# Second pass of an attention: a start four score units later, then three products pairs per step until it has caught up

**Trace summary.** The page is one execution under the profiler, slowest core; times in us unless marked ns, Lnnn a source line. Parts: engine busy times, 40 slices in busy tenths (PEclk is TensorE's granted clock), DMA queues, the critical chain, the costliest instruction groups (busy, mean ns, idle before and its releaser), DMA issues.

```text
span 264.2 us, 5559 instructions; the slowest of 8 cores (261.9 to 264.2 us)
## 1 busy us (share of the span) xinstructions
PE 228.2 (86%) x2103; PEld 159.0 (60%) x2103; DVE 206.5 (78%) x484; ACT 145.3 (55%) x304; POOL 105.1 (40%) x105
## 2 busy tenths in 40 slices
PE   1779979888879778828999999999998999999992
PEld 0433343343334465406668778877987888889992
DVE  7786856999998498789999899978895766396553
ACT  2436746888878564994655665455432542622220
POOL 6713354000001111189999999978781001000000
PEclk9999977999999999995999999999999999999998
DMA  5889930000000000000000000000000000000000
GB/s 123 232 151 236 286 106 1 4 1 3 1 3 0 2 2 0 1 0 2 0 0 2 0 4 2 2 0 4 2 2 0 2 2 1 0 2 20 0 0 22
DMA packets 9961, 8.10 MB, mean 31 GB/s; under 512 B 3600, under 2 KB 8784, under 8 KB 9936
## 3 DMA queue, kind: packets, MB, share of 16 engines
q1 hardware_dynamic: 9504, 7.74, 11.7%
q10 hardware_dynamic: 432, 0.02, 0.1%
HBM read 7.46 MB, written 0.26 MB: 29 GB/s over the span
## 4 chain that ended last, share of the span: by engine, by line
PE 67%; DVE 9%; ACT 8%; POOL 7%; issue 3%; DMA 3%; SPq 1%; ACTq 0%; DVEq 0%
PE bank L1129 59%; PE bank L1374 4%; POOL left L540 3%; POOL left L544 2%; DMA left<-in_L_attn_W_o_u 1%; PE bank L1298 1%; ACT right L628 1%; POOL left L528 1%; POOL left L533 1%; DMA right<-NMT 1%; SPq L427 1%; DVE NM L905 1%; ACT L621 1%; ACT NMT L616 1%; DVE acc L1108 1%
## 5 line engine op out<-in xcount | busy, mean ns | idle before, releaser
L1129 PE MATMUL bank<-right 128*32 128x256 f32 (+3 forms) x496 | 53.2, 369 | 7.6 <-DMA right<-NMT 2.4
L905 DVE TENSOR_REDUCE NM<-bank 128x1 f32<-128x512 f32 x64 | 40.7, 684 | 9.5 <-PE bank L1129 9.5
L1129 PEld LDWEIGHTS bank<-right 128*32 128x32 f32 (+2 forms) x496 | 20.2, 104 | 37.0 <-issue 11.4
L628 ACT ACTIVATE right<-bank 128x512 f32<-128x512 f32 x64 | 34.5, 595 | 10.2 <-PE bank L1129 10.0
L540 POOL TENSOR_TENSOR left<-left,frec 128x1024 f32<-128x1024 f32 x16 | 30.4, 1902 | 1.1 <-DVE frec L1010 1.1
L1129 PE MATMUL bank<-right,w 128*128 128x256 f32 x128 | 30.6, 382 | 0.3 <-DVE right L1095 0.3
L722 ACT ACTIVATE right<-bank 128x256 f32<-128x256 f32 x32 | 12.2, 383 | 26.5 <-PE bank L1129 21.7
L1095 DVE TENSOR_TENSOR right<-right,bank 128x256 f32<-128x256 f32 x32 | 13.3, 420 | 15.3 <-ACT right L722 15.1
L1129 PEld LDWEIGHTS bank<-right,w 128*128 128x128 f32 x128 | 23.1, 191 | 3.2 <-DVE right L1095 0.7
L681 ACT ACTIVATE left<-left 128x1024 f32<-128x1024 f32 (+1 forms) x16 | 16.0, 1000 | 13.9 <-POOL left L533 13.9
L1033 DVE RECIPROCAL left<-left 128x128 f32<-128x128 f32 x16 | 15.0, 938 | 10.5 <-ACT left L704 10.5
(11 more groups left out here) (229 smaller groups left out, 428.7 us busy)
## 6 DMA issues: line engine op xcount, KB each, us to landing
w<-in_L_ffn_W SPq DMA_DIRECT2D x2, 1024.0 KB, 11.1
left<-in_L_attn_Wq SPq DMA_DIRECT2D x1, 512.0 KB, 5.9
left<-in_L_attn_Wk SPq DMA_DIRECT2D x1, 512.0 KB, 6.5
wv<-in_L_attn_Wv SPq DMA_DIRECT2D x1, 512.0 KB, 5.9
wo<-in_L_attn_Wo SPq DMA_DIRECT2D x8, 64.0 KB, 5.5
right<-NMT SPq DMA_DIRECT2D x32, 1.0 KB
left<-in_L_wmod SPq DMA_DIRECT2D x1, 384.0 KB, 8.2
xin<-in_L_attn_x SPq DMA_DIRECT2D x1, 256.0 KB, 3.4
```

What stands on the lines that cost most here:

```text
L628: nc.scalar.activation(PT[:, 2 * (q % 2):2 * (q % 2) + 2, x, :], bank[3 + p % 3][:, :].rearrange("p (c t) -> p c t", c=2), ACT.Exp, scale= ...
L905: nc.vector.tensor_reduce(NM[:, i, h:h + 1], bank[u % 3][:, :], AX.X, ALU.max, negate=True).then_inc(S["s1_red"], 1)
L1129: return nc.tensor.matmul(o, l, r, start=start, stop=stop)
```

**Starting point.**

| what | value |
|---|---|
| time, median of 3 runs | 266.6 us (265.52 to 267.25) |
| time of the profiled execution | 266.29 us |
| its span, slowest core (core 2) | 264.2 us |
| spans of cores 0 to 7 | 262.0, 263.0, 264.2, 263.4, 264.0, 262.5, 261.9, 262.1 us |
| mean granted clock of cores 0 to 7 | 0.982, 0.972, 0.970, 0.975, 0.970, 0.975, 0.982, 0.980 |
| busy on core 2: PE, DVE, ACT, POOL | 228.2, 206.5, 145.3, 105.1 us |
| row maximum of a unit (L905, DVE) | 64 times, 684 ns each |
| exponential of a pair (L628, ACT) | 64 times, 595 ns each |
| chain that ended last | PE 67%, DVE 9%, ACT 8%, POOL 7%, issue 3%, DMA 3% |
| the DMA of maxima in that chain | 1% of the span |

**Computes.**

```python
H, D = 16, 8                                   # heads, head size; T = 512 tokens
qkv = x @ W_qkv_v.T @ W_qkv_u.T
scores = jnp.einsum('bhtd,bhsd->bhts', q, k) * scale
attn = jax.nn.softmax(scores.astype(jnp.float32), axis=-1)
y = jnp.einsum('bhts,bhsd->bhtd', attn, v)
y = y @ W_o_v.T @ W_o_u.T
# then a 4-bit quantised gated feed-forward, a linear attention with
# softmax feature maps (16 heads of 64), and a mixture of eight experts
```

**Modification.** The loop over u takes two score units a step. Before, from u = 16 on, each step also takes two pairs of the second pass. Now pairs begin at u = 20; at u = 20, 22, 24 and 26 three pairs are taken, then two. By the end of u = 26 both orders have taken 12 pairs, and from there on the order is the same.

```diff
-S2_FROM = 16
+S2_FROM, S2_LATER = 16, 4
...
-        if u >= S2_FROM:
-            second(2)
+        if u >= S2_FROM + S2_LATER:
+            second(3 if u < S2_FROM + 3 * S2_LATER else 2)
```

**Forecast.** TensorE, VectorE and ScalarE were taken to bound by turns. Slow-clock core 2 would win 1.0 us, a full-clock core 6 nothing; core 3's span capped the gain at about 0.9 us: 265.7 us, range 264.0 to 267.2.

**After the run.** New time over old: 1.0081, so slower.

The changed kernel takes 268.37 us (median of 5 runs, 267.89 to 268.58), the kernel before 266.6 us; the ratio is 1.0081 with a 95% interval of 1.0049 to 1.0112. Forecast was 265.7 us, and the time lies above the forecast range, which ended at 267.2. Every ratio here leaves out executions in which a whole die ran slow, or whose time was more than 1.5% above the fastest of the same kernel.

A forecast was written before the change was run, and what follows sets the result against it.

The forecast's parts named there:

- The DMA wait would be filled: TensorE's 1.72 us idle after units 16 and 17, slowest core: filled by four units, not saved whole; first pair near 38.2 us.
- Removing the wait need not remove the slow clock: After the wait the clock is down, full only in the 44th microsecond; core 1 drops to 0.50 without such a wait.
- On a core with slow clock the transposes come at 46.0 us: Group 0's transposes on core 2: from 46.98 to near 46.0 us, 1.0 us won, from 6.2 us of full-speed work.
- On a core at full clock, with neither wait nor slow clock before, nothing is lost: transposes near 44.5 us: Group 0's transposes without slow clock: start near 44.5 us, against 44.63 before on core 6, where nothing is won.
- The four maxima in place of the wait: Four score units moved into the DMA wait: about 4 x 0.65 = 2.6 us of VectorE, partly overlapped; no matmul added.
- A core near 263.4 us caps the gain: Core 3, without slow clock, has a span only 0.8 us below the slowest, capping the gain at about 0.9 us.
- The slow side: thinner work puts more cores at half clock, 268 us: TensorE's thinner work in 36 to 38 us, half clock through dense catch-up: 268 us; slower by over 1% given 0.05.

**Why the prediction was wrong.**

The point of comparison in what follows is where TensorE turns the first and the second round's result by two transposes. It stands at the same place of both orders, and behind it nothing differs. All starts are from one profiled execution of each kernel.

The main cause of the slower time is the slow clock over the catch-up. On two cores of the changed kernel TensorE ran at 0.50 for 10.4 us, where no core of the kernel before did so for more than 7.0 us. Only these two turned the second round's result later (54.28 and 54.50 us) than the slowest core of before (52.96); the four with a spell of about 7 us did so at 52.42 to 52.86. With 18 matmuls of no use added, so that TensorE had less idle time and no core lost its clock there, the changed kernel took 266.01 us instead of 268.37 (ratio 1.0006 instead of 1.0081), so the spells cost it 2.0 to 2.4 us.

The second cause is the order itself, and it is why nothing was gained. The second pass starts 2 us later than a core without the DMA wait could start it (first exponential at 38.34 us instead of 36.37), and the catch-up is not free. On cores at full clock the first round's result is turned at 45.88 to 46.08 us instead of 44.55 to 44.93, and the second's 1.2 us later by the means. With matmuls of no use in both orders and the clock full on every core there, the changed order was still 0.8 us later, and 0.9 by the median core span. By the time of the slowest core this cost does not show: so filled, the two orders have ratios of 1.0006 and 0.9997, with intervals of 0.9979 to 1.0033 and 0.9951 to 1.0042.

The kernel before was itself 2.35 us behind its best on its slowest core at the first round's transposes (46.98 and 44.63 us), by the DMA wait and the slow clock together. The change took the wait away, let the slow clock strike more and longer, and added the cost of the order.

Point by point:

- **The DMA wait would be filled.** Right. It was 1.72 us on the slowest core and is gone on all.
- **Removing the wait need not remove the slow clock.** Right, and understated: six cores instead of four had a slow spell in the profiled execution, and the two longest lasted 10.4 us instead of 7.0.
- **On a core with slow clock the transposes come at 46.0 us.** This step failed, and it sets the time. Measured: 46.35 to 46.78 on four cores, 47.71 and 48.09 on two, 2.1 us past the forecast on the slowest. The estimate took one spell over 36.5 to 43.3 us. On the two worst cores it began at 39 us and covered the whole catch-up, where TensorE, not VectorE, sets the pace: 22 matmuls ahead of the transposes took 3.01 us there and 1.72 on a core at full clock. The work was also put too low, at 6.2 us at full speed: on core 6 of the kernel before, at full clock, TensorE was busy for 7.64 us over the same part of the order.
- **On a core at full clock, with neither wait nor slow clock before, nothing is lost: transposes near 44.5 us.** This step failed too. They start at 45.88 us. The sum took ScalarE's 12 exponentials from 38.2 us, which came out at 45.8, and let the transposes come while the last were still running. It left out what TensorE must do in order ahead of them: the second product with the values, 16 matmuls, which had been done before score unit 27 and now stood behind it, 1.37 us with the last pairs, and a copy of 0.38 us. An earlier catch-up does not mend it: with four pairs at u = 20 and 22, and so no backlog behind unit 27, TensorE waited for exponentials instead, and the transposes came at 45.48 to 45.86 us. Half of the delay does: with pairs from u = 18 on they came at 44.40 to 45.10 us.
- **The four maxima in place of the wait.** The forecast took from them only that the wait is filled. They did not let VectorE release the later units sooner either: unit 27 went out at 43.47 us where a core of the kernel before had 43.44, since VectorE's cast took 1.8 us, up to the end of a GpSimd multiply that ended at 42.58 us on the one and 42.55 on the other. With the multiply held back, the changed kernel's transposes came 0.6 us sooner, but so did those of the kernel before, and the difference between the orders stayed 1.2 us.
- **A core near 263.4 us caps the gain.** The cap went by one core's span without asking what made it late: its transposes were at 44.84 us, and its surplus came from a slow spell between 84 and 92 us.
- **The slow side: thinner work puts more cores at half clock, 268 us.** This is nearly what came, 268.37 us, yet the range ended at 267.2 us. The mechanism was named but priced at nothing in the sum, though TensorE's wait on VectorE in that stretch had been worked out.

TensorE's clock falls on some cores and not on others in the same program, and not at the same time: at 36.4, 37.0, 38.0 and 39.0 us after, and not at all on two cores, with the order of work the same on all. What picks the core and the moment stays open, and whether the small setup matmuls ahead of this stretch have a part in it was not tried. The Trainium skill, "TensorE: Matmul & The Clock Gate", section "What's actually happening", tells of a gate steered by how busy the engine has been, observed by a free-running monitor, with two levels; the rows agree on the two levels, 1.00 and 0.50, and a spread between cores fits a monitor that does not start with the kernel.

**What to carry to other kernels.**

Before delaying a consumer to fill a wait, look at all cores: here only the two slowest had the wait (1.72 and 1.32 us), and the best ones had none and paid for the delay in full. Count what the catch-up puts ahead of the next fixed point on every in-order engine, TensorE as well as the one with the longest sum, and set it against that point's time. A stretch where TensorE waits often may cost more by its clock than by its idle time, above all when the densest work comes right behind.

**What the runs showed of the hardware.**

The clock can fall with short idle times only: on the changed kernel's core 3 TensorE's longest wait between 35 and 39 us was 0.57 us, and it was busy for 0.43 and 0.79 us in two successive microseconds, and it ran at 0.50 from 39.0 to 49.3 us. It need not fall: core 2 had the same wait of 0.57 us, was busy for 0.43 and 0.77 us in the same two microseconds, and kept 1.00. Eighteen extra matmuls of 256 columns in those gaps and just ahead of them, some 0.1 us each at full clock (four such took 0.40 us), took the spell away on all eight cores of the profiled execution and made the kernel 2.0 to 2.4 us shorter. How much of them is needed was not tried.

A 128x8 cast on VectorE took 1.8 us instead of 0.17, up to the end of a GpSimd multiply of 128x1024 elements, and a start 0.76 us sooner only made it that much longer. With the multiply held back it took 0.17 us on all eight cores.
